# A GNN kernel's exponential units: clipped exponential plus rectified value, read twice from PSUM

## The edit

A unit becomes min(exp(v), 1) + relu(v), which is elu(v) + 1. ScalarE reads PSUM twice, once for the exponential and once for the rectified value; VectorE does one operation on two SBUF tiles. The one too much is taken out of the next layer's bias (the column sums of its weights, from new setup matmuls), out of the taps (a bias of -1) and, after the last layer, out of the bias of part D. The scheduler's steps and durations change with it, and so the order on all engines.

```diff
+            for l in range(1, LAYERS):
+                pe.matmul(ps[:, 1, l + 3:l + 4], root[:, l, :], ones[:], start=True, stop=True)
...
+            dve.tensor_scalar(bn2s[:], raw[:, 3:4], -0.5, None, ALU.add)
+            dve.tensor_copy(b_up[:, 0:1], b_rel[:, 0:1])
...
+            dve.tensor_tensor(b_up[:, 1:LAYERS], b_rel[:, 1:LAYERS], ps[:, 1, 4:3 + LAYERS], ALU.subtract)
...
             add("A_e0", k, "act", 0.7, ("A_l0", k))
-            add("A_m0", k, "dve", 0.43, ("A_e0", k))
-            add("A_h0", k, "dve", 0.75, ("A_m0", k))
+            add("A_r0", k, "act", 0.6, ("A_l0", k))
+            add("A_h0", k, "dve", 0.69, ("A_e0", k), ("A_r0", k))
...
-        tap("A", 1, "A_p1", s.ps["T"][:])
+        tap("A", 1, "A_p1", s.ps["T"][:], bias=w["minus"][:])
...
     for st, l in (("A", 0), ("A", 1), ("B", 2), ("B", 3)):
-        step(f"{st}_e{l}", b[st + "_ex"][:], ACT.Exp, (f"{st}_l{l}", 0),
-             bias=w["b_rel"][:, l:l + 1])
+        step(f"{st}_e{l}", b[st + "_ex"][:], ACT.Exp, (f"{st}_l{l}", 0), bias=w["b_up"][:, l:l + 1])
+        step(f"{st}_r{l}", b[st + "_m"][:], ACT.Relu, (f"{st}_l{l}", 0), bias=w["b_up"][:, l:l + 1])
...
-    step("D_u", b["D_h"][:], ACT.Identity, ("D_up", 0), bias=w["bn2h"][:])
+    step("D_u", b["D_h"][:], ACT.Identity, ("D_up", 0), bias=w["bn2s"][:])
...
     def elu(stage, l, ex, m, to, *freed):
-        simple(f"{stage}_m{l}", lambda j: dve.tensor_scalar(m[:], ex[:], 1.0, -1.0, ALU.min, ALU.add),
-               (f"{stage}_e{l}", 0))
-        simple(f"{stage}_h{l}",
-               lambda j: dve.scalar_tensor_tensor(out=to[:], in0=s.ps[stage][:], scalar=w["b_rel"][:, l:l + 1], in1=m[:],
-                                                op0=ALU.add, op1=ALU.max), (f"{stage}_m{l}", 0), *freed)
+        simple(f"{stage}_h{l}", lambda j: dve.scalar_tensor_tensor(out=to[:], in0=ex[:], scalar=1.0, in1=m[:],
+                                                                   op0=ALU.min, op1=ALU.add),
+               (f"{stage}_e{l}", 0), (f"{stage}_r{l}", 0), *freed)
```

More of the change, by code:

```diff
@@ L62, in load_weights @@
     root, rel = tile("root", [P, LAYERS, D]), tile("rel", [P, LAYERS, D])
-    b_rel = tile("b_rel", [P, LAYERS])
+    b_rel, b_up = tile("b_rel", [P, LAYERS]), tile("b_up", [P, LAYERS])
     w1, wlin = tile("w1", [P, HG]), tile("wlin", [HG, D])
@@ L76, in load_weights @@
     ones, half, ident = tile("ones", [P, 1]), tile("half", [P, 1]), tile("ident", [P, P])
+    minus, bn2s = tile("minus", [P, 1]), tile("bn2s", [P, 1])
     bz = tile("bz", [P, 1])
@@ L142, in _ @@
             dve.memset(half[:], 0.5)
+            dve.memset(minus[:], -1.0)
             dve.memset(wc[:], 0.0)
@@ L412, in stream_graph @@
             add("A_e1", k, "act", 0.7, ("A_l1", k))
-            add("A_m1", k, "dve", 0.43, ("A_e1", k))
-            add("A_h1", k, "dve", 0.75, ("A_m1", k), ("B_l2", k), ("A_p2", p))
+            add("A_r1", k, "act", 0.6, ("A_l1", k))
+            add("A_h1", k, "dve", 0.69, ("A_e1", k), ("A_r1", k), ("B_l2", k), ("A_p2", p))
             if s.source("A", k):
@@ L421, in stream_graph @@
             add("B_e2", k, "act", 0.7, ("B_l2", k))
-            add("B_m2", k, "dve", 0.43, ("B_e2", k))
-            add("B_h2", k, "dve", 0.75, ("B_m2", k))
+            add("B_r2", k, "act", 0.6, ("B_l2", k))
+            add("B_h2", k, "dve", 0.69, ("B_e2", k), ("B_r2", k))
             if s.source("B", k):
@@ L429, in stream_graph @@
             add("B_e3", k, "act", 0.7, ("B_l3", k))
-            add("B_m3", k, "dve", 0.43, ("B_e3", k))
-            add("B_h3", k, "dve", 0.75, ("B_m3", k), ("B_p3", k))
+            add("B_r3", k, "act", 0.6, ("B_l3", k))
+            add("B_h3", k, "dve", 0.69, ("B_e3", k), ("B_r3", k), ("B_p3", k))
             add("B_tx", k, "pe", 0.5, ("B_h3", k))
@@ L659, in stream_scalar @@
     if s.tap:
-        tap("A", 1, "A_p1", s.ps["T"][:])
-        tap("A", 2, "A_p2", s.ps["T"][:])
-        tap("B", 3, "B_p3", s.ps["T"][:])
+        tap("A", 1, "A_p1", s.ps["T"][:], bias=w["minus"][:])
+        tap("A", 2, "A_p2", s.ps["T"][:], bias=w["minus"][:])
+        tap("B", 3, "B_p3", s.ps["T"][:], bias=w["minus"][:])
         tap("C", 4, "C_g1", narrow)
```

## The computation

```python
h = jnp.maximum(_layernorm(x, axis=-1), 0.0)
# _L0_gnn_ref, 4 layers, D = 128, X = h at first
for l in range(4):
    agg = segment_sum(X[src], dst, n) * inv_deg
    out = agg @ Ws_rel[l] + bs_rel[l] + X @ Ws_root[l]
    X = jax.nn.elu(out)
x = x + X
```

## Baseline

| | before |
|---|---|
| median of 3 runs | 4164.9 us (4159.43 to 4166.71) |
| profiled execution | 4162.68 us, span 4160.4 us, mean granted TensorE clock 0.878 |
| VectorE busy over the span | 3054.2 us (73%) |
| ScalarE busy | 2534.3 us (61%) |
| TensorE matmul busy | 3117.0 us (75%) |
| GpSimd busy | 2516.1 us (60%) |
| hop gathers on GpSimd, 980 | 997.9 us, mean 1018 ns, median 997 ns |
| clips all_A_m, and as many all_B_m | 246 each (492 units) |
| window 400 to 500 us (prelude): PE, DVE, ACT, POOL | 87.0, 82.6, 81.0, 67.3 us |
| window 1200 to 1300 us (layer) | 91.8, 76.2, 81.3, 64.3 us |
| window 2300 to 2400 us (edge) | 100.0, 54.7, 62.6, 34.6 us |
| window 2600 to 3100 us (hop), of 500 us | 370.0, 419.3, 309.6, 349.3 us |

### Profiler output for the unedited kernel

How to read it: one execution, slowest core, us unless ns; L and a number is a source line. 1 busy time by engine, 2 the same in 40 slices (tenths; PEclk the granted TensorE clock), 3 DMA queues, 4 the chain that set the end, 5 groups by cost and what they waited for, 6 DMA issues and landing times. The chain is left out here.

```text
span 4160.4 us, 54651 instructions
## 1 busy us (share of the span) xinstructions
PE 3117.0 (75%) x14310; PEld 1853.0 (45%) x14310; DVE 3054.2 (73%) x10792; ACT 2534.3 (61%) x5181; POOL 2516.1 (60%) x2398
## 2 busy tenths in 40 slices
PE   5788887568898887677849998767777777777630
PEld 1445544335555554345524443444444444444420
DVE  6787877866777776778765544878888888888850
ACT  1577876598777755666836654656566656656500
POOL 2688641287676685777523320766766676677776
PEclk9899998789999997889879999888888988989855
DMA  2234434334454452123323321333333333333321
GB/s 77 69 110 105 123 104 163 106 104 148 146 160 146 137 167 72 52 54 113 127 66 101 102 88 56 123 105 110 121 107 110 111 116 104 114 118 109 106 81 41
DMA packets 277352, 444.23 MB, mean 107 GB/s; under 512 B 68134, under 2 KB 105176, under 8 KB 276787
## 3 DMA queue, kind: packets, MB, share of 16 engines
q1 hardware_dynamic: 204850, 321.10, 23.0%
q0 software_dynamic: 72192, 119.64, 10.7%
HBM read 222.39 MB, written 219.37 MB: 106 GB/s over the span
## 5 line engine op out<-in xcount | busy, mean ns | idle before, releaser
L2260 POOL DMA_INDIRECT hop_V<-hop_table,g_row x980 | 997.9, 1018 | 433.3 <-issue 321.7
L1499 POOL DMA_INDIRECT layer_V<-table,g_row x294 | 303.0, 1030 | 143.2 <-issue 86.3
L1795 POOL DMA_INDIRECT gcn_V<-table,g_row x294 | 306.7, 1043 | 119.5 <-issue 97.6
L2308 DVE TENSOR_TENSOR_SCAN hop_agg<-g_follows,hop_agg,hop_ps 128x512 f32<-128x512 uint8 x250 | 317.7, 1271 | 70.0 <-PE hop_ps L2283 69.5
L2321 DVE SCALAR_TENSOR_TENSOR hop_rows<-hop_ps,g_mix,YT 128x128 f32<-128x128 f32 x1000 | 278.4, 341 | 76.7 <-PE hop_ps L2283 76.2
L642 ACT ACTIVATE all_A_xn<-all_A_x,all_L_nm,all_L_rs 128x128 f32<-128x128 f32 x492 | 202.0, 483 | 173.0 <-DVE all_L_nm L723 171.0
L2283 PE MATMUL hop_ps<-w_ident,hop_V 128*128 128x128 f32 x1000 | 183.1, 314 | 156.0 <-DMA hop_V<-hop_table,g_row 155.5
L2283 PE MATMUL hop_ps<-w_ident,hop_agg 128*128 128x128 f32 x1000 | 191.7, 325 | 88.8 <-DVE hop_agg L2308 88.2
L2283 PEld LDWEIGHTS hop_ps<-w_ident,hop_V 128*128 128x128 f32 x1000 | 130.7, 159 | 227.4 <-DMA hop_V<-hop_table,g_row 206.7
L642 ACT ACTIVATE all_D_xn<-all_C_out,all_L_nm,all_L_rs 128x128 f32<-128x128 f32 x492 | 201.4, 483 | 18.1 <-DVE all_L_nm L723 18.1
L2283 PEld LDWEIGHTS hop_ps<-w_ident,hop_agg 128*128 128x128 f32 x1000 | 139.0, 166 | 163.2 <-DVE hop_agg L2308 144.5
(11 more groups left out here) (540 smaller groups left out, 9700.8 us busy)
## 6 DMA issues: line engine op xcount, KB each, us to landing
hop_table<-hop_rows SPq DMA_DIRECT2D x225, 256.0 KB
layer_mean<-mean SPq DMA_DIRECT2D x100, 256.0 KB
all_A_x<-in_x SPq DMA_DIRECT2D x98, 256.0 KB
out<-all_E_o SPq DMA_DIRECT2D x98, 256.0 KB
table<-pre_all_tap SPq DMA_DIRECT2D x75, 256.0 KB
table<-layer_em SPq DMA_DIRECT2D x75, 256.0 KB
hop_V<-hop_table,g_row POOLq DMA_INDIRECT x980
hop_table<-pre_all_tap SPq DMA_DIRECT2D x50, 256.0 KB
```

The costliest lines, as they stand in the source:

```text
L1499: pool.indirect_dma_start(V[q % LV][:, t * D:(t + 1) * D], None, T[l], bass.IndirectOffsetOnAxis(index[:, k:k + 1], 0), bounds_check=slots ...
L1795: pool.indirect_dma_start(V[q % GV][:, t * HG:(t + 1) * HG], None, T[4 + p], bass.IndirectOffsetOnAxis(g["row"][:, k:k + 1], 0), bounds_ch ...
L2260: pool.indirect_dma_start(V[q % HV][:, t * D:(t + 1) * D], None, table(p), bass.IndirectOffsetOnAxis(g["row"][:, k:k + 1], 0), bounds_chec ...
L2308: steps.mark("run", dve.tensor_tensor_scan(agg[q % HA][:], follows[:, span_of(q % NCH)], bank(q)[:], before, ALU.mult, ALU.add))
```

## Forecast, written ahead of the run

The prediction took GpSimd's gathers in the hop stage, the longest, as the bound. Slower gathers +15 us, shorter pass ends -6 us and a busier ScalarE +5 us gave +14 us, hence 4178 us, range 4135 to 4225.

## On the chip

Change in run time: -0.45%.

The changed kernel is faster: 4146.63 us median (4139.77 to 4147.53, 5 runs) against 4163.44 us (4159.43 to 4166.71, 5 runs), a ratio of 0.9955 with a 95% interval of 0.9942 to 0.9968. The profiled execution took 4139.92 us, at the low end of its five, so the two traces differ by a little more (22.3 us of span) than the medians do (16.8 us).

A forecast was written before the change was run, and what follows sets the result against it.

The forecast's parts named there:

- +15 - 6 + 5: Whole kernel: slower gathers +15 us, shorter pass ends -6 us, busier ScalarE in the first stage +5 us; together +14 us.
- the tail at the nine pass ends: Hop stage: the only part of its path that less VectorE work can shorten, put at 6 us gained.
- GpSimd sets the pace of the hop stage: Hop stage, from about 2600 us: gathers follow each other after a fixed 0.30 us gap; VectorE and ScalarE have room.
- 99.2 us in 7 waits: Hop stage: the only real wait of GpSimd, at the ends of passes, within 316.8 us of idle time.
- Longer gathers, +15 us: Hop stage: gathers starting during a VectorE operation on two SBUF inputs end late, 1.38 us instead of 1.00; 15 us more.
- The rule of the square: Hop gathers: delay grows with the square of the VectorE operation's length, so 20 us of excess becomes some 35 us.
- ScalarE above 90% in the first stage, +5 us: First stage: ScalarE, at 81%, goes above 90% with the second activation, put at 5 us lost.
- The layer and edge stages follow TensorE and stay: Layer and edge stages: paced by TensorE, so no change in their time.
- The rival of the prediction: Hop stage: VectorE delays everything behind it; 236 us less shortens pass ends and middle stages by 40 us, 4125 us; faster 0.29.

## Review

### Why the prediction was wrong

The forecast was 4178 us (4135 to 4225), slower; the kernel became faster, 4146.63 against 4163.44 us, ratio 0.9955.

**The main cause of the measured outcome is the changed order of the instructions, which the prediction did not price at all.** The change tells the program's list scheduler that an exponential unit takes 0.69 us of VectorE instead of 1.18, and the whole program is laid out anew. With that order but the old clip and the old sum from PSUM, the kernel took 4129.22 us, 0.9927 of the kernel before: more gain than the whole change. With the new operations but the old order it took 4198.56 us, 1.0094. In differences of these ratios, times 4159 us, the order gives about 30 us where the operations are the old ones and about 58 us where they are the new ones, and the operations cost about 12 us in the new order and 39 us in the old. Telling the scheduler of a lighter VectorE alone, with no operation changed, gave 0.9889; telling it of a second 0.6 us step on ScalarE per unit alone gave 0.9999.

**The step that failed** is the sum, +15 - 6 + 5: it holds costs and gains of the operations alone and puts the new order at nothing, without a reason. It shows in the sentence that the relief of VectorE "can shorten only the tail at the nine pass ends, which I put at 6 us". A pass end is the time in which GpSimd waits between the last gather of one hop pass and the first of the next. These waits fell by 23.9 us, from 127.5 to 103.6 us. The order alone, with all of the old work on VectorE, took away 18.0 us (109.5 us left). The same relief of VectorE in the old order took away nothing (130.0 us). What became shorter is the stretch from the end of a pass's last gather to the start of VectorE's last scan of that pass: 7.1 us on average before, 4.2 us after, 4.8 us with the order alone, 7.5 us with the new operations in the old order. Less was queued on VectorE ahead of that scan. Another 11.4 us were gained before the hop stage, of which the order alone, with the old operations, gave 8.8 us.

**What the terms say of the operations holds in one of the two orders.** Within the new order, going from the old to the new operations made the hop gathers 17.4 us longer (993.5 to 1010.9 us) and the pass ends 5.9 us shorter (109.5 to 103.6 us), near the +15 and the -6. Within the old order the gathers got 11.4 us longer, the pass ends 2.5 us longer, and the whole cost was 39 us. So even the price of the operations hangs on the order; the traces don't show why it is so much higher in the old one.

**GpSimd sets the pace of the hop stage: right.** Its idle time ahead of the hop gathers, 409.4 us after the change, is the gap of 0.30 us behind each of some 970 gathers (295.6 us), the pass ends (103.6 us) and the stage's start (10.3 us). The real waits were put too low, though: 99.2 us in 7 waits leaves out two of the nine pass ends, which the profile counts as "issue". All nine were 127.5 us.

**Longer gathers, +15 us: the mechanism right, the size near in the hop stage, too small for the kernel.** The rule of the square gives 33.5 us where the prediction says "some 35", so +13.5 by its own working. The hop gathers got 13.0 us longer in all (997.9 to 1010.9 us). A gather that starts behind a new sum takes 1.26 us on average; one behind a clip took 1.13 us. Before, gathers behind clips and behind the two older operations with two SBUF inputs carried 18 us above the median gather; after, those behind new sums and the same two carried 33 us. The square has a reason in the trace: a gather is late by what is left of the operation, so a longer one both catches more gathers and holds each of them longer. But gathers get longer in the stages ahead as well. With the rectified value kept in PSUM, so that VectorE's sum has one input in SBUF, the kernel took 4092.76 us, ratio 0.9836: the form with two SBUF inputs costs about 49 us in the changed kernel. The Trainium skill, page "SBUF — State Buffer", section "🔬 SBUF: two separate sides", says that VectorE and GpSimd share a port pair under an exclusive lock, taken by a VectorE operation with two SBUF inputs (against a GpSimd operation that reads SBUF) or in a two-port mode. The trace agrees for gathers that start inside such an operation, 1.26 us against 1.00; these gathers read their row numbers from an SBUF tile. It doesn't show the other direction: the new sums that start during a hop gather take 679 ns on average, the others of that stage 683 ns.

**ScalarE above 90% in the first stage, +5 us: seen there, not at the end.** From 440 to 540 us ScalarE was busy for 92.4 us instead of 82.1, though only 83.4 from 400 to 500 us. With the rectified value and its activation left out the layer stage began 5.3 us earlier, but the hop stage only 0.7 us, and the kernel took 4140.32 us, ratio 0.9950, the same as the change within the noise.

**"The layer and edge stages follow TensorE and stay": wrong for the layer stage.** From its first gather to that of the next stage it became 6.8 us longer (795.9 to 802.7 us), and with the sum reading PSUM it became 14.0 us shorter again while its gathers lost 13.9 us. The edge stage became 2.6 us shorter (474.2 to 471.6 us). The gcn stage, for which the prediction has no word, became 9.2 us shorter.

**The rival of the prediction**, 236 us less on VectorE being worth 40 us, has the right sign by chance: with that relief in the old order the kernel was slower, and in the new order it was faster without the relief.

### What to carry to other kernels

Where a program schedules itself from assumed durations, a change of an operation is two changes; time the new order with the old operations, and the old order with the new ones, before crediting either. The order is a parameter of its own: here numbers in the scheduler that were further from the measured durations (nothing for a clip that takes 0.43 us) gave 0.9889 with no operation changed. And where GpSimd's gathers are the bounding work, try keeping one input of a frequent VectorE operation in PSUM; for the 492 sums of this kernel that was worth 49 us.

### What the runs showed of the hardware

- A gather on GpSimd that starts while VectorE runs an operation on two SBUF tiles takes 1.26 us instead of 1.00 on average (83 of 980). The same operation with one input in PSUM leaves it at 1.00 us.
- The delay is what is left of the operation, less about 0.1 us: 68 of 69 hop gathers that start 0.05 to 0.57 us into such a sum, which takes 0.68 us, end 1.53 to 1.57 us after its start.
- VectorE's sum over 128x512 f32 takes 683 ns from two SBUF tiles and 677 ns with one of them in PSUM (means of 492): reading PSUM costs nothing here, while the old form, which also read a bias and took a maximum, took 738 ns (why it is longer was not tried).
- ScalarE's rectifier over 128x512 took 661 ns into PSUM and 687 ns into SBUF (means of 492). The Trainium skill, page "ScalarE: Activation LUTs", section "Step-by-step: what each stage is for", calls PSUM the lower-latency destination; by these two means the trace agrees.
